# Attention and mixture-of-experts layer: later sends spread over four blocks, an output ring of eight, weight loads on SyncE, wider norm steps on GpSimd

**Profile.** How to read it: one execution, slowest core, us unless ns; L and a number is a source line. 1 busy time by engine, 2 the same in 40 slices (tenths; PEclk the granted TensorE clock), 3 DMA queues, 4 the chain that set the end, 5 groups by cost and what they waited for, 6 DMA issues and landing times.

```text
span 334.8 us, 8072 instructions
## 1 busy us (share of the span) xinstructions
PE 268.3 (80%) x2538; PEld 192.5 (58%) x2538; DVE 214.9 (64%) x700; ACT 163.4 (49%) x359; POOL 149.2 (45%) x213
## 2 busy tenths in 40 slices
PE   6819994999999999879788868899499999997000
PEld 2702553656566565635444448789399989896000
DVE  4829883888889889789869524652354222998270
ACT  4600763666676766547434744344245445464212
POOL 9380220222222310107357813347886444678831
PEclk9965996999999999999985979999699999999655
DMA  7690019619090936902001121123112224601121
GB/s 205 168 299 9 0 27 246 206 32 193 17 198 13 178 54 143 153 2 73 26 32 42 57 67 42 35 62 90 50 56 81 65 66 118 202 26 58 55 94 31
DMA packets 38371, 29.88 MB, mean 89 GB/s; under 512 B 2998, under 2 KB 33718, under 8 KB 38332
## 3 DMA queue, kind: packets, MB, share of 16 engines
q1 hardware_dynamic: 33724, 20.03, 27.2%
q0 software_dynamic: 2496, 5.15, 4.6%
q10 hardware_dynamic: 2112, 4.19, 3.8%
HBM read 12.42 MB, written 14.85 MB: 81 GB/s over the span
## 4 chain that ended last, share of the span: by engine, by line
PE 54%; DVE 17%; issue 8%; POOL 7%; DMA 6%; ACT 3%; SPq 2%; ACTq 2%; POOLq 0%; DVEq 0%
PE pO L1417 10%; PE pO L1219 7%; DVE nm L791 6%; PE pR L1187 6%; PE pS L1206 6%; POOL xg L519 3%; PE pS L1395 3%; PE pS L1400 3%; PE pS L1402 3%; PE pS L1401 3%; DMA kD<-kT 2%; PE pS L1161 2%; PE pS L1167 2%; PE pS L1162 2%; PE pS L1163 2%
## 5 line engine op out<-in xcount | busy, mean ns | idle before, releaser
L678 ACT ACTIVATE e_ring<-pS 128x512 f32<-128x512 f32 x128 | 74.3, 599 | 71.2 <-PE pS L1206 61.8
L791 DVE TENSOR_REDUCE nm<-pR 128x2 f32<-128x512 f32 x128 | 84.1, 686 | 21.8 <-PE pR L1187 21.4
L529 POOL DMA_INDIRECT yg<-wst,y_to x46 | 46.3, 1006 | 45.0 <-DVE y_to L1018 30.4
L1187 PE MATMUL pR<-kD,qT 128*128 128x512 bf16 x128 | 53.1, 419 | 10.8 <-DMA kD<-kT 7.8
L1206 PE MATMUL pS<-qT,kD 128*128 128x256 bf16 x256 | 51.1, 285 | 6.3 <-ACT e_ring L678 6.1
L1417 PE MATMUL pO<-w_f,e_ring 128*128 x368 | 52.6, 287 | 0.9 <-ACT e_ring L733 0.9
L1012 DVE TENSOR_TENSOR xs_lo<-pS,xs_hi 128x128 bf16<-128x128 f32 x46 | 13.2, 287 | 54.7 <-ACT xs_hi L717 54.4
L1417 PEld LDWEIGHTS pO<-w_f,e_ring 128*128 128x128 f32 x368 | 45.5, 194 | 1.8 <-issue 1.1
L519 POOL DMA_INDIRECT xg<-x1w,posu x32 | 32.4, 1013 | 31.3 <-issue 25.2
L507 POOL CAST nm_cols<-nm 128x16 bf16<-128x16 f32 x12 | 3.0, 253 | 84.9 <-DVE nm L791 79.8
L733 ACT ACTIVATE e_ring<-pS 128x512 f32<-128x512 f32 x46 | 27.4, 597 | 26.1 <-PE pS L1402 25.6
(11 more groups left out here) (221 smaller groups left out, 514.9 us busy)
## 6 DMA issues: line engine op xcount, KB each, us to landing
xg<-blank SPq DMA_DIRECT2D x7, 780.0 KB, 9.3
x_row<-xg SPq DMA_DIRECT2D x46, 65.0 KB, 1.9
kD<-kT SPq DMA_DIRECT2D x32, 64.0 KB, 2.1
wst<-w ACTq DMA_DIRECT2D x2, 1024.0 KB, 8.5
kD<-yg SPq DMA_DIRECT2D x3, 512.0 KB, 5.2
xg<-blank SPq DMA_DIRECT2D x1, 1105.0 KB, 13.0
xg<-blank SPq DMA_DIRECT2D x1, 1040.0 KB, 8.9
xT_f<-xT SPq DMA_DIRECT2D x4, 256.0 KB, 11.3
```

The lines of the kernel that those rows point to most:

```text
L529: nc.gpsimd.indirect_dma_start(out=yg[k], out_offset=bass.IndirectOffsetOnAxis(ap=y_to[:, b:b + 1], axis=0), in_=y_sb[:, b % Y_RING, :], i ...
L678: nc.scalar.activation(e_ring[:, h // 2 % 4, h % 2].rearrange("p c t -> p (c t)"), pS[:, h % 2, :], ACT.Exp, scale=SCALE).then_inc(exp_don ...
L791: V.tensor_reduce(nm[:, tc, h:h + 2], pR[:, u % 2, :].rearrange("p (h t) -> p h t", t=T), AX_X, ALU.max, negate=True).then_inc(max_done, 1)
L1187: mm(pR[:, u % 2, :], qT[:, par, g, tc * P:(tc + 1) * P], kD[:, par, g, 2 * pair:2 * pair + 2, :], start=True, stop=True).then_inc(max_sco ...
```

**Old kernel.**

| what | value |
|---|---|
| median of 3 runs | 336.66 us (336.65 to 338.11) |
| the profiled execution | 337.03 us, its span 334.8 us |
| granted TensorE clock, mean | 0.906 |
| PE busy | 268.3 us (80%) |
| DVE busy | 214.9 us (64%) |
| ACT busy | 163.4 us (49%) |
| POOL busy | 149.2 us (45%) |
| issue of the two w1 transfers by ScalarE (L614) | at 15.9 and 16.4 us, 462 to 553 ns each |
| attention steps | about 24 to 190 us |
| expert blocks | about 194 to 309 us |
| last combination and norms | 309 us to the end |

**Task.**

```python
qkv = x @ w_qkv + b_qkv                 # q and k are rotated by the head's number
attn = softmax(q k^T / sqrt(8))         # per head
x = layernorm(x + (attn v) @ w_fc + b_fc)

logits = x @ Wg + bg
vals, idx = top_k(logits, 2)
combine = one_hot(idx, 8) weighted by softmax(vals)
h = gelu(x @ W1[e] + b1[e])             # e = 0..7, 128 -> 512
y = h @ W2[e] + b2[e]                   # 512 -> 128
x = inner_norm(x + sum_e combine[e] * y[e]) * gamma + beta
x = layernorm(x)
```

**Change tried.**

- The eight sends of the fourth chunk, which stood together ahead of the delivery of block 8, are made two at a time ahead of the deliveries of blocks 7 to 10; the exponential behind them moves to block 12, and the four additions of beta by one block each.
- The ring of saved outputs has eight rows in a tile of its own, where it had four in a part of `wst`.
- SyncE issues the four weight loads (two of w1, two of w2), one after the key copies of sequences 0 and 1 and one after those of sequences 2, 3 and 4, where ScalarE issued two before step 0 and two after it. The blank fills of `xg` are dealt out 1, 1, 2, 3, 3, 0 over six steps, where it was two in each of the first five.
- The split of the experts' biases (`output_biases`) moves from the start of the last attention step on VectorE to its end; `rank2`, `oT0`, `cnt0` and some other items change places in the last three steps.
- For the first twelve tiles GpSimd works out the norms' factors for four tiles at a time, where it was two. The order of combinations and inner norms changes to suit, and ScalarE makes two pairs of output tiles together and the others after the last block.

```diff
@@ -43,7 +43,7 @@
 MAPW = 32
 XW = D + 2
 SPARE = 2 + SBLK[0] * P
-X_RING, S_RING, G_RING, Y_RING = 6, 3, 4, 4
+X_RING, S_RING, G_RING, Y_RING = 6, 3, 4, 8
 BROWS = 34
 
 
@@ -168,7 +168,7 @@
         e_of = sb("e_of", [P, SPANS, MAPW])
         umap = sb("umap", [1, SPANS, MAPW], I32)
         g_f = e_ring[:].rearrange("p a h c t -> p (a h) (c t)")
-        y_sb = wst[:, 1, 0:Y_RING * D].rearrange("p (n d) -> p n d", d=D)
+        y_sb = sb("y_sb", [P, Y_RING, D])
         y_got = kD[:].rearrange("p a g j t -> p (a g j t)").bitcast(F32).rearrange("p (n k d) -> p n k d", k=2, d=D)
         acc = xb
         x1b = wst[:, 0, :].rearrange("p (n d) -> p n d", d=D)
@@ -250,14 +250,21 @@
         FULL_VECTOR = ["m12", "m13", "oT0", "m14", "oT1", "m15", "m0", "m1", "shB", "m2", "m3", "fc", "m4", "m5",
                        "k0", "m6", "m7", "k1", "m8", "m9", "q0", "m10", "shA", "m11", "q1"]
 
...
-        LAST = [["rank2", "m12", "oT0"], ["m13", "cnt0"], ["m14", "oT1"], ["m15"], ["attT", "pref0"], [], [], ["shB", "pv0", "fc"], [], ["pv1"], [], [], [], [], [], ["pv2", "pv3"]]
-        LAST_VECTOR = ["m12", "rank2", "oT0", "m13", "m14", "oT1", "cnt0", "m15", "nB", "shB", "pref0", "fc"]
...
+        LAST = [["rank2", "m12"], ["m13", "oT0", "cnt0"], ["m14", "oT1"], ["m15"], ["attT", "pref0"], [], [], ["shB", "pv0",
+                "fc"], [], ["pv1"], [], [], [], [], [], ["pv2", "pv3"]]
+        LAST_VECTOR = ["m12", "rank2", "oT0", "cnt0", "m13", "m14", "oT1", "m15", "nB", "shB", "pref0", "fc", "bias"]
 
         TAIL = [["oT0", "oT1"], ["attT"], ["fc"], ["x3"], ["gate3"], ["rank3", "cnt1"], ["pref1"]]
 
@@ -330,10 +337,15 @@
         FILLS = [(0, e * UNITS[0], (e + 1) * UNITS[0] + (e == NE - 1)) for e in range(NE)] + [
             (1, 0, NE * UNITS[1] // 2), (1, NE * UNITS[1] // 2, NE * UNITS[1] + 1)]
 
+        FILLS_AFTER = (1, 1, 2, 3, 3, 0)
         FINALS = {}
-        for i, what in enumerate([("C", 0), ("C", 1), ("I", 0), ("C", 2), ("I", 1), ("C", 3), ("I", 2), ("C", 4), ("I", 3), ("C", 5),
-                                  ("I", 4), ("I", 5)]):
+        for i, what in enumerate([("C", 0), ("C", 1), ("C", 2), ("I", 0), ("C", 3), ("I", 1), ("C", 4), ("I", 2), ("C", 5), ("I", 3), ("I", 4)]):
             FINALS[FIRST[1] + 4 + i] = what
+
+        NORM_PARTS = [slice(CT * c, CT * (c + 1)) for c in range(NC - 1)] + [slice(TC * q, TC * (q + 1)) for q in (6, 7)]
+
+        def norm_part(q):
+            return q // 2 if q < 6 else q - 3
 
         OUTPUTS = [(c, [0, 1, 2, 3]) for c in SPAN_CHUNKS[0]] + [(NC - 1, tiles) for tiles in HALF_TILES]
 
@@ -376,11 +388,24 @@
                 sp.dma_start(xg[k][first * P:after * P, :].rearrange("(n p) w -> p n w", p=P),
                              blank[:, None, :].to_broadcast([P, after - first, XW])).then_inc(emptied, 16)
 
+            def load_weights(k):
+
+                if k < 2:
+                    sp.dma_start(wst[:, k, :].rearrange("p (e h) -> p e h", e=4), w1[4 * k:4 * (k + 1)].rearrange("e d h -> d e h")).then_inc(in_w[k], 16)
+                else:
+                    sp.dma_start(w2_f[:, 4 * (k - 2):4 * (k - 1)],
+                                 w2[4 * (k - 2):4 * (k - 1)].rearrange("e (m p) d -> p e m d", p=P)).then_inc(in_w[k], 16)
+
+            load_weights(0)
             sp.wait_ge(empty, 1)
+            filled = 0
             for s in range(NB - 2):
                 diagonal(s + 2, s % 2)
-                for fill in FILLS[2 * s:2 * s + 2]:
+                if s < 3:
+                    load_weights(s + 1)
+                for fill in FILLS[filled:filled + FILLS_AFTER[s]]:
                     blank_units(*fill)
+                filled += FILLS_AFTER[s]
 
             out_tiles = out.rearrange("(n p) d -> p n d", p=P)
 
@@ -508,13 +533,13 @@
                 pool.wait_ge(nm_hi, 2 * b + k + 1)
                 nc.gpsimd.tensor_tensor(cols[:, :, :, at + 1], whole, cols[:, :, :, at], ALU.subtract).then_inc(nm_ready, 1)
 
-            def send(c):
+            def send(c, tiles):
 
                 k = span_of_chunk(c)
                 pool.wait_ge(placed, c + 1)
                 pool.wait_ge(first_kept, c + 1)
                 pool.wait_ge(x1_done, CT * (c + 1))
-                for n in range(CT * c, CT * (c + 1)):
+                for n in [CT * c + t for t in tiles]:
                     for choice in range(2):
                         nc.gpsimd.indirect_dma_start(
                             out=xg[k], out_offset=bass.IndirectOffsetOnAxis(ap=posu[:, choice, n:n + 1], axis=0),
@@ -563,58 +588,53 @@
             deviation(1)
             pool.wait_ge(emptied, 16 * len(FILLS))
             pool.wait_ge(ids_done, 1)
-            send(0)
+            send(0, range(CT))
             deviation(2)
-            send(1)
-            send(2)
+            send(1, range(CT))
+            send(2, range(CT))
             gap_exponential(0, slice(0, UNITS[0]), 3)
 
             seen = 0
 
-            def norm_deviation(k, q):
+            def norm_deviation(k, part):
 
                 nonlocal seen
-                tiles = slice(TC * q, TC * (q + 1))
+                tiles = NORM_PARTS[part]
+                n = tiles.stop - tiles.start
                 seen += 1
-                pool.wait_ge(mv2_done[k], TC * (q + 1))
+                pool.wait_ge(mv2_done[k], tiles.stop)
                 nc.gpsimd.tensor_tensor(var2[:, k, tiles], mv2[:, k, tiles, 1], lc[:, LATE["eps"]][:, tiles], ALU.add).then_inc(var2_done, 1)
                 if k:
-                    nc.gpsimd.tensor_tensor(minus2[:, tiles], blank[:, 0:TC], mv2[:, 1, tiles, 0], ALU.subtract).then_inc(minus_done, 1)
+                    nc.gpsimd.tensor_tensor(minus2[:, tiles], blank[:, 0:n], mv2[:, 1, tiles, 0], ALU.subtract).then_inc(minus_done, 1)
                 pool.wait_ge(var2_done, seen)
                 nc.gpsimd.tensor_tensor(rs2[:, k, tiles], var2[:, k, tiles], lc[:, LATE["mhalf"]][:, tiles], ALU.pow).then_inc(rs2_done[k], 1)
                 if k:
-                    pool.wait_ge(rs2_done[1], q + 1)
-                    pool.wait_ge(minus_done, q + 1)
+                    pool.wait_ge(rs2_done[1], part + 1)
+                    pool.wait_ge(minus_done, part + 1)
                     nc.gpsimd.tensor_tensor(offset2[:, tiles], minus2[:, tiles], rs2[:, 1, tiles], ALU.mult).then_inc(offset_done, 1)
 
             for b in range(BLOCKS):
                 if b == 2:
                     deviation(3)
-                if b == 8:
-                    send(3)
+                if 7 <= b < 7 + CT:
+                    send(3, [b - 7])
+                if b == 12:
                     gap_exponential(1, slice(UNITS[0], NT), NC)
-                if b in (12, 14, 16, 18):
-                    with_beta((b - 12) // 2)
+                if b in (13, 15, 17, 19):
+                    with_beta((b - 13) // 2)
                 deliver(b)
                 if b in FINALS:
-                    part, q = FINALS[b]
-                    norm_deviation(0 if part == "C" else 1, q)
-            norm_deviation(1, 5)
-            for k, q in ((0, 6), (0, 7), (1, 6), (1, 7)):
-                norm_deviation(k, q)
+                    what, q = FINALS[b]
+                    if q % 2:
+                        norm_deviation(0 if what == "C" else 1, norm_part(q))
+            norm_deviation(1, 2)
+            for k in range(2):
+                for part in (3, 4):
+                    norm_deviation(k, part)
 
 
         @block.scalar
         def _(act):
-            src = [w1[0:4].rearrange("e d h -> d e h"), w1[4:8].rearrange("e d h -> d e h"),
-                   w2[0:4].rearrange("e (m p) d -> p e m d", p=P), w2[4:8].rearrange("e (m p) d -> p e m d", p=P)]
-
-            def load_weights(k):
-                if k < 2:
-                    act.dma_start(wst[:, k, :].rearrange("p (e h) -> p e h", e=4), src[k]).then_inc(in_w[k], 16)
-                else:
-                    act.dma_start(w2_f[:, 4 * (k - 2):4 * (k - 1)], src[k]).then_inc(in_w[k], 16)
-
             act.wait_ge(in_xT[0], 16)
             nc.scalar.activation(xT_hi[:, 0:CH], xT_f[:, 0:CH], ACT.Copy).then_inc(x_hi_done, 1)
             act.wait_ge(b_zero, 7)
@@ -692,11 +712,7 @@
                 nc.scalar.activation(o_sb[:].rearrange("p g t -> p (g t)"), pO[:].rearrange("p a t -> p (a t)"),
                                      ACT.Copy).then_inc(o_done, 1)
 
-            load_weights(0)
-            load_weights(1)
             step(0, 0)
-            load_weights(2)
-            load_weights(3)
             for s in range(1, NB - 3):
                 step(s, s % 2)
             for s in range(NB - 3, NB):
@@ -718,7 +734,7 @@
 
             def outer_norm(q):
 
-                act.wait_ge(offset_done, q + 1)
+                act.wait_ge(offset_done, norm_part(q) + 1)
                 if q >= 4:
                     act.wait_ge(out_done[q // 2 - 2], 16)
                 for n in range(TC * q, TC * (q + 1)):
@@ -746,9 +762,10 @@
                     if what == "x3":
```

(32 more changed lines are left out.)

**Outcome.** Faster: a run takes 5.6% less time than it did.

| | before | after |
|---|---|---|
| median | 336.65 us (336.3 to 338.11, 4 runs) | 318.4 us (315.62 to 320.24, 4 runs) |
| span of the profiled execution | 334.8 us | 317.9 us |
| granted TensorE clock, mean | 0.906 | 0.935 |

The ratio of after to before is 0.9443, with a 95% interval from 0.9353 to 0.9533: faster by 18 us in the medians, and by 16.9 us in the two profiled spans. The profiled execution of the kernel after took 320.11 us, one of the two slower of its four (the others took 315.62 and 316.69 us).

What follows compares the result with a forecast made beforehand. The prediction took the time to be bounded by waits at five places that do not overlap, so gains add: 5 + 2 + 1 + 6 + 5 = 19 us, giving 317.7 us, range 313.5 to 323.5 us.

Steps and rivals of the forecast that it cites:

- ScalarE's issue after the first attention step: After the first attention step: with SyncE issuing the two w2 loads, ScalarE's exponentials no longer wait; about 5.0 us go.
- The first key copies: At the start: the w1 loads come behind the key copies instead of sharing the DMA engines with them; 2 us estimated.
- The bias split: Last attention step: the split leaves VectorE's way to the last placement, but GpSimd is still busy with sends; 1 us.
- The sends and the ring: Expert blocks: two sends per block and eight rows remove ScalarE's slot wait; with the slow clock behind it, 6 us.
- The end: After TensorE's last product: norms four tiles at a time halve their number between GpSimd's deliveries; 5 us of the 6.
- The strongest way to be slower: Three steps: GpSimd's sends and SyncE's queued weight loads delay key copies by 6.8 us each, eating the 19 us; about 338 us.

**Why the prediction was right, and which of its terms were off.**

The forecast was 317.7 us, a gain of 19 us in five places; the medians were 336.65 and 318.4 us. The change made the kernel faster because it took waits away, and nearly none of its work: with only the four weight loads moved from ScalarE to SyncE the kernel took 328.13 us, 0.981 of the time before (0.968 to 0.994), and was 9.9 us ahead in its trace; the eight sends spread and the longer ring together took 6.5 us from the trace of the changed kernel; with only the norms worked out four tiles at a time the last delivery moved by 3.4 us. The main cause is the weight loads: at the end of the second attention step, where of the change only the loads, and the blank fills dealt out with them, can have acted, the kernel is already 9.3 us ahead, of the 16.9 us between the two profiled spans.

**ScalarE's issue after the first attention step: 5 us forecast, 6.3 measured.** The forecast was that ScalarE starts no exponential while it issues the two w2 loads. The mechanism was right. With only the two w2 loads moved, the time from the end of the first step (step 0) to that of the second fell from 24.53 to 18.27 us. The chain of waits showed two issues of 0.85 and 3.93 us there, and from the start of ScalarE's copy to that of its next exponential the time fell from 5.74 to 0.92 us, 4.8 us. The rest, 1.4 us, goes with TensorE's clock behind the stop: from 56 to 74 us it had a granted clock of 0.89 before, and 1.00 from 48 to 64 us after. That the clock accounts for all of it was not tested.

**The first key copies: 2 us forecast, 3.1 measured.** The forecast took it that w1 shares the DMA engines with the copies. That w1 in flight makes the copies late was shown: with w1 left to ScalarE and w2 moved, the last copy of the first sequence took 7.87 us to land; with w1 behind the copies on SyncE's queue, 3.26 us. From 20 to 24 us, with w1 and copies in flight, the busy share of the 16 DMA engines was 1.05 before. The Trainium skill says the same in DMA: Bandwidth & Descriptors, section "Issuing engines are not separate DMA queues": DMAs of different issuing engines end on the same 16 DMA engines and interleave. This case's traces agree, with 7.87 against 3.26 us. The same section of the Trainium skill has it that the sequencer's time to initiate a DMA is usually small relative to the DMA itself. Here ScalarE's sequencer was held for 0.85 us on a w2 load that landed after 10.2 us, but for 3.93 us on one that landed after 12.3 us, a third of it. For the second the measurement decides, and the cost was that of the exponential behind it.

**The bias split: 1 us forecast, 1.3 measured to the first block's transpose, of which about 0.4 are the change's.** The forecast was that the split of the experts' biases leaves VectorE's way to the last placement. From the end of the second attention step to the first transpose of the experts it took 122.00 us before and 120.74 us after. But three kernels that keep the old order (only the loads moved, only the ring longer, only the sends spread) took 121.10 to 121.18 us. The 0.9 us they gain lie in the seventh attention step, 23.47 us at a granted clock of 0.93 before, and 22.5 us at 1.00 in those three and after. With the new order alone it was 120.45 us. The new order had the third chunk's sends begin 10.31 us behind the second's where it was 11.38 in those three, but after the change the last send, beside the split, took 1.73 us in place of 0.97. So this term was too large, and the measured 1.3 us is in the main luck: the profiled execution before had a slow stretch there, as had those with only the w2 loads moved and only the norms by four (0.93 too).

**The sends and the ring: 6 us forecast, 5.8 measured (6.5 by block 20, less 0.7).** The forecast was that two sends per block and a ring of eight rows take away ScalarE's wait for a slot and TensorE's stop behind it. Both are gone. The forecast did not ask whether one half would do. The ring alone also took 6.5 us away, but lost 3.7 by block 22, where VectorE waited 2.12 us for a beta addition that stood behind GpSimd's late deliveries; from block 8 to block 30 it gained 2.9 us. The spread sends alone gained 4.1 us there, with 4.8 us of waits for a slot left. The changed kernel's loss of 0.7 us lies between blocks 22 and 24. In VectorE's timeline the last step of the combination's weights for 128 x 4 values, 0.16 us with the kernel before, takes 1.69 us and ends 0.03 us behind the fourth beta addition (245.13 and 245.10 us), and VectorE's next cast of a block's values starts only then. That this is all of the 0.7 us was not tested:

```profile
243.44 1.69 DVE L1021 TENSOR_TENSOR wt<-ex,wt 128x4 f32<-128x4 f32 x1
```

**The end: 5 us forecast, 3.3 measured to the last delivery, 3.0 at the end of the span.** This term was mis-sized. The forecast counted 1 us of lag between TensorE's last product and GpSimd's last delivery, for norm work between deliveries. Before, the last block was saved at 308.47 us and delivered 6.1 us later; in the changed kernel it is saved at 293.81 us and delivered at 297.44, still 3.6 us later: two norm parts, of about 1.5 and 1.6 us with their handovers, still lie ahead of the last two deliveries. A part for four tiles takes 1.04 us for its power where one for two took 0.72, so half the parts are not half the work, and the last two parts stand in the lag.

**The step that was missing: the slow clock at the first expert blocks, 2.6 us lost.** The forecast counted the clock once, as a gain behind the sends. After the change TensorE stood for 3.5 us ahead of the first block and then had a granted clock of 0.50 (1.2 GHz) from 185 to 191 us, where it was 0.72 from 195.7 to 201.7 us before, and 0.72 from 200 to 206 us, where it was 1.00 from 206 to 212 us before. The eight traces fall into two groups. The kernel before and those with only the four loads moved, the ring longer, the sends spread or the norms by four took 19.2 to 19.6 us from the first transpose to the save of block 4, with a clock of 0.80 or 0.81 in the last attention step, 0.72 in the first 6 us of the experts and 1.00 between the saves of blocks 2 and 4. The changed kernel (21.8 us), the one with only the w2 loads moved (22.0 us) and the one with only the new order (21.3 us) had 1.00, 1.00 and 0.90 in the last attention step, and 0.82 between blocks 2 and 4. The loss is there with two of the loads moved and not with all four, and it is there without the new order. So no part of the change accounts for it alone; it goes with where the slow stretches fall, and what decides that was not shown.

That the sum came within 1 us of the median owes something to luck. It was too small by 2.6 us at three places (1.26 + 1.08 + 0.27), 0.9 us of them from the slow stretch of the profiled execution before, and too large by 2.2 us at the sends and the end (0.16 + 2.0), and it left out a loss of 2.6 us. So the total was right, and the terms are off by up to 2.0 us, besides the loss that stood in none.

**The strongest way to be slower did not happen.** The forecast named it: key copies in one queue with the weight loads would be held up in three steps. From the end of the third step to that of the fourth it took 18.3 us both before and after (91.95 to 110.22 us, 82.61 to 100.89 us), and the copies' median landing stayed at 2.1 us. SyncE issues each load behind the copies that the next step needs.

**What to carry to other kernels.**

Look at what an engine's sequencer issues, not only at what the engine computes: a load that no one needs for over 100 us cost 6.3 us because it stood ahead of a critical exponential, and another cost 3 us because it was in flight beside a small copy that everything waited for. For a burst on a shared engine, try a longer ring and spreading together: here each alone left a wait, of 4.8 us for a slot or of 2.12 us at another consumer. When an engine delivers in order at the end, count the work ahead of its last two deliveries, not the total saved. And before a gain is credited to a part of a change, compare the stretch with kernels that lack that part: here 0.9 of 1.3 us came without it.

**What the runs showed of the hardware that was not expected.**

**A slower clock at the start went with a faster start.** In the kernel with only the order of the last steps changed, TensorE had a granted clock of 0.54 from 9 to 12 us, and step 0 still ended 3.7 us earlier than before (45.44 against 49.15 us). Behind the late projections ScalarE came later to the w1 loads (19.29 against 15.86 us), and the first sequence's key copies had landed before them. Two of the six profiled kernels that leave w1 with ScalarE show it (the other is the one with only the sends spread, 0.50 from 9 to 12 us); the two that issue it behind the copies have the early end of step 0 by program order. Whether this also explains the spread of the unprofiled executions of the kernel before was not shown.

**GpSimd's additions stretch small instructions of VectorE.** `y_row` takes a median of 0.209 us over the 46 blocks after, but 1.52 us beside an addition of beta:

```profile
239.95 1.52 DVE L1033 SCALAR_TENSOR_TENSOR y_row<-x_row,e_of 128x1 f32<-128x1 f32 x1
```

```profile
240.26 1.19 POOL L575 TENSOR_TENSOR wst<-x1w,lc 128x512 f32<-128x512 f32 x1
```

The start of the addition lies 0.31 us behind that of `y_row`, and both end within 0.02 us (241.47 and 241.45). The same is seen in all 27 overlaps of a `y_row` and a beta addition in the eight traces: `y_row` ends 0.03 us behind the addition. The Trainium skill's page SBUF — State Buffer, section "SBUF: two separate sides", says that VectorE and GpSimd share a pair of ports that one of them holds for a whole instruction, for VectorE's operations with two SBUF inputs among others; the equal ends agree with a `y_row` that waits the addition out. The Trainium skill gives the pair to whichever starts first; by the records that was `y_row`, which alone would have been over at 240.16 us, and in 18 of the 27 overlaps its record starts first, so that the trace does not agree with this part. The other way round, a send that takes 0.97 us took 1.73 us beside the bias split (1.27 us), both before and after; with only the new order it took 1.06 us, as the split began behind it. What these overlaps cost in all was not shown.
